# Attention weights times V: two batches of three chunk pairs in a step instead of three of two

## The chip, the cores and the metric

One Trainium2 chip, one NeuronCore. The metric is the time of one execution on the device in microseconds (us). The core has five engines with queues of their own: TensorE (PE; its weight loads are shown as PEld), VectorE (DVE), ScalarE (ACT), GpSimd (POOL) and SyncE (SP), which here only issues DMAs. ScalarE issues some DMAs too (ACTq). The engines order themselves by semaphores.

## The reference

The input x is 16 sequences of 256 positions of 128 values. Three layers are added to it:

```
x = x + 0.5 * moe(layernorm(x))
x = x + attention(layernorm(x))
x = x + 0.5 * moe(layernorm(x))
```

The change is in the attention, which for each sequence and each of 16 heads of 8 values computes

```
q, k, v = x@Wq, x@Wk, x@Wv            c = cumsum(log_sigmoid(x@Wf))
scores  = q k^T * 8**-0.5 + c_i - c_j, masked to j <= i
out     = softmax(scores) @ v ;  result = out @ Wo
```

## The kernel before

The three layers run one after another. The middle of the run is the attention: a software pipeline with one sequence per step and six parts (`j` = 0 to 5) in each step. In one step TensorE works for five sequences at different stages; three matter here. `S` is sequence s, whose scores are computed and whose row maxima VectorE finds (L794). `X` is sequence s-1: its scores are computed again, turned (keys on the partitions), with the maxima folded in (L901), and ScalarE takes the exponential out of PSUM (L733, written to `a_weights`). `T` is sequence s-2, whose output is finished. There are 12 score groups in a step, two in each part: groups 0 to 3 by L881, 4 to 11 by two matmuls of L886, each closed by a mask matmul of L889. There are 12 turned groups too, two in each part. Two turned groups make a *chunk pair* `k` = 0 to 5, which is the unit of `times_v`.

`times_v` (L904 to L916) multiplies a chunk pair of exponentials with V. It is 8 matmuls of 128 columns whose weights are 32 columns wide: four of them use four column groups of the array side by side and write 32 partitions each of an output bank. Every matmul with fp32 operands leaves two rows in the trace, so two chunk pairs appear as "x32". All other work of TensorE uses the array whole. Chunk pairs 0 and 1 make the first half of the queries (output bank 0), 2 to 5 the second (bank 1).

Around it in a step, in TensorE's own order (each part begins with two score groups):

- part 0: the maxima of the second half of X are transposed (L930); turned groups 0, 1
- part 1: V of the next sequence (L960); turned groups 2, 3; a batch of `times_v`
- part 2: the normalised x of a later sequence is transposed (L967); turned groups 4, 5; forget gate (L1008)
- part 3: the maxima of the first half of S are transposed (L930); turned groups 6, 7; the second output of T is turned (L925); a batch of `times_v`; q and k of a later sequence (L1011, L1012)
- part 4: turned groups 8, 9; the attention output of T is transposed (L991)
- part 5: turned groups 10, 11; the first output of X is turned (L925); output projection of T (L997); a batch of `times_v`

ScalarE copies results out of PSUM: the output bank for L925 (`copy_out`, L738), the forget gate (L755), the transposed attention output (L784, for L997); it computes two exponentials in each part (L733), and in parts 0 and 3 sends the maxima to their rows with two DMAs (L725) that stand between the two exponentials. VectorE has two row maxima in each part (L794), and in part 5 also L860 and L864 (the cumulative sum), L822 and L824 (division by the sum of the weights), L871 (adds the projection to x). GpSimd masks the diagonal of the exponentials.

Score group p needs the row maximum of group p-2, which reads the same bank; turned group n needs the exponential of group n-2. The steps s = 2 to 13 have all stages. In the first and last ones some are missing, and from s = 15 on parts of the next layer stand between the attention's.

Of the kernel before, what the change touches and what calls it, by code (L numbers as in the profile page):

```python
# [17 lines left out]
def at_least(eng, sem, value):  # L18

    if isinstance(value, int) and value <= 0:  # L20
        return
    eng.wait_ge(sem, value)
# [443 lines left out]
def attention_layer(nc, ctx, c, made, banks, x_all, S_LEN, before):  # L466
# [249 lines left out]
    def scalar(act):  # L716
        def copy_max(i, s, t):
            act.wait_ge(max_t_ready, i * 2 + t + 1)
            at_least(act, max_in[t], i * 16 * 2)
            nc.scalar.activation(max_t[t][:, :], side_bank[0:2 * H, 0:P], ACT.Copy).then_inc(max_copied, 1)  # L720

        def send_max(i, s, t):
            act.wait_ge(max_copied, i * 2 + t + 1)
            for k in range(2):
                act.dma_start(raw(q_rows[s % 3])[KR + k:KR + k + 1, :, t * P:(t + 1) * P],  # L725
                              raw(max_t[t])[k * H:(k + 1) * H, :]).then_inc(max_in[t], 16)

        def exp(i, s, n):
            act.wait_ge(wt_ready, i * 12 + n + 1)
            if n % 2 == 0:  # L730
                at_least(act, av_done, i * 6 + n // 2 - 5)
            half = 4 * (n % 2)
            nc.scalar.activation(weights[n // 2][:, half:half + 4, :].rearrange("p h n -> p (h n)"),  # L733
                                 wt_bank[n % 2][:, :], ACT.Exp).then_inc(wt_exp, 1)

        def copy_out(i, s, t):
            act.wait_ge(av_done, i * 6 + (6 if t else 2))
            nc.scalar.activation(out_t[:, t], out_bank[t][:, 0:2 * P], ACT.Copy).then_inc(out_copied, 1)  # L738

        def part(i, s, j):  # L740
            S, X, T = 0 <= s < NSEQ, 0 <= s - 1 < NSEQ, 0 <= s - 2 < NSEQ
            V, F, n = 0 <= s + 1 < NSEQ, 0 <= s + 2 < NSEQ, i + 3
            if j == 0 and X:
                copy_max(i - 1, s - 1, 1)
            if j == 2 and V:
                act.wait_ge(v_ready, i + 2)
                at_least(act, av_done, (i - 1) * 6)
                nc.scalar.activation(v_sb[(s + 1) % 3][:, :, 0:3:2, 0:HD],
                                     side_bank[:, 0:2 * D].rearrange("p (n w d) -> p n w d", w=2, d=HD),
                                     ACT.Copy).then_inc(v_copied, 1)  # L750
            if j == 3 and S:
                copy_max(i, s, 0)
            if j == f_part(s) + 1 and F:
                act.wait_ge(f_ready, n)
                nc.scalar.activation(f[:, :], proj_bank[0:H, 0:N], ACT.Copy).then_inc(f_copied, 1)  # L755
            if j == f_part(s) + 2 and F:
                act.wait_ge(qk_ready, n)
                at_least(act, q_stored, (n - 1) * 16 * 3)
                at_least(act, k_stored, (n - 1) * 16 * 3)
                nc.scalar.activation(q_parts[:, 0, :], q_ps, ACT.Copy, scale=SCALE)  # L760
                nc.scalar.activation(k_parts[:, 0, :], k_ps, ACT.Copy).then_inc(qk_hi_done, 1)
            if j == 2 and F:
                act.wait_ge(xt_ready, n)
                nc.scalar.activation(xt[:, :], proj_bank[:, 0:N], ACT.Copy).then_inc(xt_copied, 1)
            if X:
                exp(i - 1, s - 1, 2 * j)
            if j == 0 and X:
                send_max(i - 1, s - 1, 1)
            if j == 3 and S:
                send_max(i, s, 0)  # L770
            if X:
                exp(i - 1, s - 1, 2 * j + 1)
            if j == 4 and X:
                copy_out(i - 1, s - 1, 0)
            if j == 2 and T:
                copy_out(i - 2, s - 2, 1)
            if j == f_part(s) + 2 and F:
                act.wait_ge(neg_abs_done, n)
                nc.scalar.activation(exp_f[:, :], neg_abs[:, :], ACT.Exp).then_inc(exp_done, 1)
                act.wait_ge(exp_done, n)  # L780
                nc.scalar.activation(log_f[:, :], exp_f[:, :], ACT.Ln, bias=1.0).then_inc(log_done, 1)
            if j == 4 and T:
                act.wait_ge(attn_t_ready, i - 1)
                nc.scalar.activation(attn_t[:, :], side_bank[:, 0:N], ACT.Copy).then_inc(attn_t_copied, 1)  # L784
        return part
# [88 lines left out]
    def tensor(pe):  # L874
# [29 lines left out]
        def times_v(i, s, k):  # L904

            pe.wait_ge(wt_exp, i * 12 + 2 * k + 2)
            pe.wait_ge(wt_causal, i * 6 + k + 1)
            if k == 0:
                at_least(pe, attn_done, i * 2 - 1)
            if k == 2:  # L910
                at_least(pe, attn_done, i * 2)
            b, w = s % 3, weights[k]
            for half in range(2):
                for g in range(NG):
                    u, t, jt = (2 * k + half, 0, 0) if k < 2 else (k - 2, 1, half)
                    last = nc.tensor.matmul(out_bank[t][32 * g:32 * (g + 1), u // 2 * P:(u // 2 + 1) * P],  # L916
                                            v_sb[b][:, jt * H // 2 + 2 * g + u // 2, u % 2:u % 2 + 2, :].rearrange("p a c -> p (a c)"),
                                            w[:, 4 * half + g, :], start=jt == 0 and u == 0, stop=jt == t and u % 2 == 1,
                                            skip_group_check=True)
            last.then_inc(av_done, 1)  # L920
# [12 lines left out]
        def part(i, s, j):  # L933
            S, X, T = 0 <= s < NSEQ, 0 <= s - 1 < NSEQ, 0 <= s - 2 < NSEQ
# [63 lines left out]
                                            start=True, stop=True)  # L998
                last.then_inc(proj_ready, 1)
            if j == 1 and T:  # L1000
                times_v(i - 2, s - 2, 4)
                times_v(i - 2, s - 2, 5)
            if (j == 3 or j == 5) and X:
                times_v(i - 1, s - 1, j - 3)
                times_v(i - 1, s - 1, j - 2)
            if j == f_part(s) and F:
                pe.wait_ge(xt_copied, n)
                nc.tensor.matmul(proj_bank[0:H, 0:N], c["Wf"][:, :], xt[:, :], start=True, stop=True).then_inc(f_ready, 1)  # L1008
# [113 lines left out]
```

## Time and profile before

| | us |
|---|---|
| median of 3 runs (lowest, highest) | 469.72 (466.66, 469.98) |
| the profiled execution's own time | 468.03 |
| its span | 465.9 |
| PE, PEld busy | 404.1 (87%), 287.6 (62%) |
| DVE, ACT, POOL busy | 362.4 (78%), 278.5 (60%), 249.7 (54%) |

The span is cut from the first to the last row of the trace. The three layers show in the page's 40 slices as about 0 to 115 us, 115 to 370 us (attention) and the rest. Busy shares say which engine is nearly full; what a moved instruction is worth is read in one step of the attention, row by row: a row gives the start, the length, the engine, the line and the tiles, and in brackets how long the engine idled ahead of it and for whom. Starts of TensorE's rows are exact to some hundredths of a microsecond, their ends are modelled, so distances are taken from start to start.

### The profile page before, as it was taken

The numbers are of one execution on the slowest core, as the hardware profiler recorded it, in microseconds if no ns is written. First come the engines' busy times: TensorE is split into PE (matmuls) and PEld (weight loads), VectorE is DVE, ScalarE is ACT, GpSimd is POOL, SyncE is SP. The second block draws the span as 40 slices with busy tenths as digits, with TensorE's granted clock in tenths as the row PEclk, the third lists the DMA queues.
The fourth block names the chain that finished last, engine by engine and source line by source line (L and its number), as shares of the span: only waits on it lengthen the run. The fifth ranks groups of instructions, "written<-read, shape, count | busy, mean of one in ns | idle before, by whom it ended". The sixth has DMA issues, their size and how long they took to land.

```text
span 465.9 us, 11688 instructions
## 1 busy us (share of the span) xinstructions
PE 404.1 (87%) x3280; PEld 287.6 (62%) x3296; DVE 362.4 (78%) x1284; ACT 278.5 (60%) x758; POOL 249.7 (54%) x431
## 2 busy tenths in 40 slices
PE   0778888775799999999999999999998898888884
PEld 0656666553466666666667666766765676666652
DVE  3989999986877786686677678677666458999995
ACT  4666777352275566657566566655656567667753
POOL 8976666543245544544554454454445435676654
PEclk9999999887999999999999999999999899999998
DMA  3311000035644354344535535443540000001001
GB/s 112 92 56 22 0 1 0 1 100 148 171 118 152 117 155 116 111 139 111 149 102 147 134 102 149 113 147 108 152 130 9 6 1 1 25 24 45 23 23 45
DMA packets 45792, 39.11 MB, mean 84 GB/s; under 512 B 5896, under 2 KB 42524, under 8 KB 45754
## 3 DMA queue, kind: packets, MB, share of 16 engines
q1 hardware_dynamic: 43706, 38.14, 29.0%
q10 hardware_dynamic: 2048, 0.53, 0.6%
q8 instruction: 17, 0.28, 0.3%
q14 instruction: 21, 0.17, 0.1%
HBM read 22.61 MB, written 15.20 MB: 81 GB/s over the span
## 4 chain that ended last, share of the span: by engine, by line
PE 43%; POOL 22%; issue 14%; ACT 8%; DVE 5%; DMA 2%; ACTq 2%; SPq 2%; POOLq 1%; DVEq 0%
PE bank L916 10%; POOL m_pair L217 9%; PE bank L901 8%; PE bank L886 6%; ACT a_weights L733 5%; POOL m_upper L221 4%; PE bank L889 4%; PE bank L881 4%; POOL m_rstd L229 3%; PE bank L997 2%; PE bank L1008 2%; ACTq L725 2%; PE bank L1011 2%; DVE a_neg_max L794 1%; DMA x_all<-in_L_attn_x 1%
## 5 line engine op out<-in xcount | busy, mean ns | idle before, releaser
L794 DVE TENSOR_REDUCE a_neg_max<-bank 128x2 f32<-128x512 f32 (+1 forms) x192 | 123.7, 685 | 62.6 <-PE bank L889 59.9
L673 POOL TENSOR_SCALAR_AFFINE_SELECT a_weights<-a_weights 128x512 f32<-128x512 f32 (+1 forms) x96 | 75.5, 787 | 108.7 <-ACT a_weights L733 104.0
L733 ACT ACTIVATE a_weights<-bank 128x512 f32<-128x512 f32 x192 | 107.0, 591 | 35.0 <-issue 22.0
L251 ACT ACTIVATE m_scaled<-bank,m_gates 128x128 f32<-128x128 f32 x256 | 72.3, 365 | 26.2 <-PE bank L417 26.2
L901 PE MATMUL bank<-a_q_rows,a_k_rows 106*128 106x512 f32 (+1 forms) x192 | 73.7, 451 | 4.9 <-ACT a_weights L733 4.9
L217 POOL TENSOR_TENSOR m_pair<-m_scaled 128x256 f32<-128x256 f32 x64 | 47.5, 742 | 50.8 <-ACT m_scaled L251 50.7
L294 DVE SCALAR_TENSOR_TENSOR m_lower<-bank,m_gates,m_lower 128x128 f32<-128x128 f32 x192 | 66.0, 344 | 2.3 <-issue 0.2
L886 PE MATMUL bank<-a_k_rows,a_q_rows 104*128 104x256 f32 x256 | 59.3, 335 | 0.4 <-DVE a_neg_max L794 0.4
L889 PE MATMUL bank<-a_mask,a_ident 128*128 128x256 bf16 (+1 forms) x176 | 56.2, 320 | 0.0
L916 PE MATMUL bank<-a_weights,a_v 128*32 128x128 f32 x1536 | 52.7, 279 | 0.0
L886 PEld LDWEIGHTS bank<-a_k_rows,a_q_rows 104*128 104x128 f32 x256 | 40.6, 194 | 14.5 <-DVE a_neg_max L794 10.1
L916 PEld LDWEIGHTS bank<-a_weights,a_v 128*32 128x32 f32 x1536 | 39.6, 111 | 8.9 <-issue 6.4
L416 PE MATMUL bank<-we_hi,m_xt_hi 128*128 128x512 f32 x64 | 32.1, 502 | 11.9 <-DVE m_lower L294 11.3
L901 PEld LDWEIGHTS bank<-a_q_rows,a_k_rows 106*128 106x128 f32 (+1 forms) x192 | 30.9, 193 | 13.4 <-ACT a_weights L733 11.4
L881 PE MATMUL bank<-a_k_heads,a_q_dense 104*128 104x512 f32 x64 | 31.1, 524 | 5.9 <-DMA a_k_heads<-k_stage 4.4
L720 ACT ACTIVATE a_max_t<-bank 32x128 fp32r<-32x128 f32 x32 | 8.5, 265 | 42.3 <-PE bank L930 42.3
L221 POOL TENSOR_TENSOR m_upper<-m_pair 128x128 f32<-128x128 f32 x64 | 29.6, 463 | 5.7 <-POOL m_pair L217 1.3
L889 PEld LDWEIGHTS bank<-a_mask,a_ident 128*128 128x128 bf16 x192 | 19.0, 99 | 19.4 <-issue 12.5
L275 ACT ACTIVATE m_xn<-x_all,m_shift,m_rstd 128x128 f32<-128x128 f32 (+1 forms) x64 | 26.3, 484 | 4.6 <-POOL m_shift L233 4.5
L416 PEld LDWEIGHTS bank<-we_hi,m_xt_hi 128*128 128x128 f32 x64 | 12.5, 196 | 22.6 <-DVE m_lower L294 22.1
L417 PE MATMUL bank<-we_hi,m_xt_hi 128*128 128x512 f32 x64 | 26.2, 409 | 0.0
L417 PE MATMUL bank<-we_lo,m_xt_hi 128*128 128x512 f32 x64 | 26.2, 409 | 0.0
(128 smaller groups left out, 828.5 us busy)
## 6 DMA issues: line engine op xcount, KB each, us to landing
a_k_rows<-k_stage SPq DMA_DIRECT2D x16, 416.0 KB
k_stage<-a_k_parts SPq DMA_DIRECT2D x48, 128.0 KB, 1.8
q_stage<-a_q_parts SPq DMA_DIRECT2D x48, 128.0 KB, 1.9
a_q_rows<-q_stage SPq DMA_DIRECT2D x64, 96.0 KB
a_k_heads<-k_stage SPq DMA_DIRECT2D x64, 52.0 KB
a_q_dense<-q_stage SPq DMA_DIRECT2D x16, 192.0 KB
x_all<-in_L_attn_x SPq DMA_DIRECT2D x8, 256.0 KB, 2.8
out_x<-x_all SPq DMA_DIRECT2D x8, 256.0 KB, 2.3
```

Of the source, the lines that this page charges most:

```text
L217: nc.gpsimd.tensor_tensor(pair[:, q % 2], scaled[:, q % 2, 0:2], scaled[:, q % 2, 2:4], ALU.add).then_inc(pair_done, 1)
L251: last = nc.scalar.activation(scaled[:, q % 2, j], y_high[q % 2][:, j * D:(j + 1) * D], ACT.Copy, scale=gates[:, s % 2, q, 4 + j:5 + j])
L294: nc.vector.scalar_tensor_tensor(out=lower[:, q % 2, j], in0=y_low[q % 2][:, j * D:(j + 1) * D], scalar=gates[:, s % 2, q, j:j + 1], in1=t ...
L417: last = nc.tensor.matmul(y_high[q % 2][:, :], x_part, w_part[:, H:2 * H], start=k == 0, stop=k == 2)
L673: nc.gpsimd.affine_select(out=diagonal, in_=diagonal, compare_op=ALU.is_ge, fill=0.0, base=0, pattern=[[0, heads.stop - heads.start], [1, P]],
L733: nc.scalar.activation(weights[n // 2][:, half:half + 4, :].rearrange("p h n -> p (h n)"), wt_bank[n % 2][:, :], ACT.Exp).then_inc(wt_exp, 1)
L794: nc.vector.tensor_reduce(neg_max[:, t, heads], score_bank[p % 2][:, :].rearrange("p (h n) -> p h n", n=(t + 1) * P), AX.X, ALU.max, negat ...
L881: nc.tensor.matmul(bank[:, :], q_dense[:, p, :], k_heads[:, p:H:NU, :], start=True, stop=False, skip_group_check=True)
L886: nc.tensor.matmul(bank[:, n * keys:(n + 1) * keys], q_rows[b][0:KR, h, P:N], k_rows[b][0:KR, h % NU, :], start=n == 0, stop=False, skip_g ...
L889: nc.tensor.matmul(own, ident16[:, :], mask16[:, 0:heads, :], start=False, stop=True, skip_group_check=True).then_inc(scores_ready, 1)
L901: nc.tensor.matmul(bank[:, :], k_rows[b][0:rows, u, jt * P:(jt + 1) * P], q_rows[b][0:rows, u:H:NU, t * P:(t + 1) * P], start=True, stop=T ...
L916: last = nc.tensor.matmul(out_bank[t][32 * g:32 * (g + 1), u // 2 * P:(u // 2 + 1) * P], v_sb[b][:, jt * H // 2 + 2 * g + u // 2, u % 2:u ...
```

## The change

On TensorE the three batches of two chunk pairs (of X in parts 3 and 5, of T in part 1) become two batches of three: chunk pairs 0, 1, 2 of X at the end of part 4, and 3, 4, 5 of T at the end of part 1 of the next step. On ScalarE the copy of the first output bank, which needs chunk pairs 0 and 1, moves from behind the exponentials of part 4 to ahead of those of part 5.

```diff
@@ scalar, part
+            if j == 5 and X:
+                copy_out(i - 1, s - 1, 0)
             if X:
                 exp(i - 1, s - 1, 2 * j)
...
             if X:
                 exp(i - 1, s - 1, 2 * j + 1)
-            if j == 4 and X:
-                copy_out(i - 1, s - 1, 0)
@@ tensor, part
             if j == 1 and T:
-                times_v(i - 2, s - 2, 4)
-                times_v(i - 2, s - 2, 5)
-            if (j == 3 or j == 5) and X:
-                times_v(i - 1, s - 1, j - 3)
-                times_v(i - 1, s - 1, j - 2)
+                for k in range(3, 6):
+                    times_v(i - 2, s - 2, k)
+            if j == 4 and X:
+                for k in range(3):
+                    times_v(i - 1, s - 1, k)
```

How the instructions stand in an engine's queue, in one of the steps inside the loop. `x8` is one chunk pair. ISA and REGISTER_ALU rows are waits on semaphores and their values. First TensorE, part 3, between L925 and q and k:

```order
 L925 MATMUL bank<-ident,a_out_t 128x128 x2
-L907 ISA
-L22 REGISTER_ALU
-L916 MATMUL bank<-a_weights,a_v 32x128 x8
-L907 REGISTER_ALU
-L916 MATMUL bank<-a_weights,a_v 32x128 x8
 L1011 MATMUL bank<-a_xt,a_wq_dgu 128x256
 L1012 MATMUL bank<-a_xt,a_wk_dgu 128x256
```

The batch is gone from between the turned output and q. TensorE, end of part 4 and start of part 5:

```order
 L901 MATMUL bank<-a_q_rows,a_k_rows 128x512
 L991 MATMUL bank<-ident,a_attn 128x128 x2
+L907 ISA
+L22 REGISTER_ALU
+L916 MATMUL bank<-a_weights,a_v 32x128 x8
+L907 REGISTER_ALU
+L916 MATMUL bank<-a_weights,a_v 32x128 x8
+L907 REGISTER_ALU
+L916 MATMUL bank<-a_weights,a_v 32x128 x8
 L22 REGISTER_ALU
 L886 MATMUL bank<-a_k_rows,a_q_rows 128x256 x2
```

Three chunk pairs now stand ahead of part 5's score groups; the two that stood at the end of part 5, behind L997, are gone in the same way. ScalarE, from the exponentials of part 4 to those of part 5:

```order
 L733 ACTIVATE a_weights<-bank 128x512
+L779 ACTIVATE a_exp_f<-a_neg_abs 16x256
+L781 ACTIVATE a_log_f<-a_exp_f 16x256
+L784 ACTIVATE a_attn_t<-bank 128x256
 L737 REGISTER_ALU
 L738 ACTIVATE a_out_t<-bank 128x256
-L779 ACTIVATE a_exp_f<-a_neg_abs 16x256
-L781 ACTIVATE a_log_f<-a_exp_f 16x256
-L784 ACTIVATE a_attn_t<-bank 128x256
 L729 REGISTER_ALU
```

L738 now comes behind L784. VectorE's, GpSimd's and SyncE's queues are the same.

## Rows read from the trace of the kernel before

**Rows 1.** L784, what it is and who waited for it, 150 to 340 us

```profile
L784 ACT ACTIVATE a_attn_t<-bank x12: 356/356/357, 154.8 to 335.6; 128x256 f32<-128x256 f32 x12
  PE bank L997: 4.6, 12
```

**Rows 2.** Timeline of TensorE: start us, us, engine line op out<-in xcount [idle before <-releaser]

```profile
224.79 0.40 PE L881 MATMUL bank<-a_k_heads,a_q_dense 104*128 104x512 f32 x1
...
226.10 0.48 PE L901 MATMUL bank<-a_q_rows,a_k_rows 109*128 109x512 f32 x1
226.80 0.50 PE L901 MATMUL bank<-a_q_rows,a_k_rows 109*128 109x512 f32 x1 [0.22 <-ACT a_weights L733]
...
228.24 0.51 PE L886 MATMUL bank<-a_k_rows,a_q_rows 104*128 104x256 f32 x2
...
231.29 0.27 PE L930 MATMUL bank<-ident,a_max_parts 128*32 128x128 f32 x1
...
231.87 0.38 PE L925 MATMUL bank<-ident,a_out_t 128*128 128x128 f32 x2
232.19 1.08 PE L916 MATMUL bank<-a_weights,a_v 128*32 128x128 f32 x32
233.20 0.70 PE L1011 MATMUL bank<-a_xt,a_wq_dgu 128*128 128x256 f32 x2
...
234.81 0.71 PE L901 MATMUL bank<-a_q_rows,a_k_rows 106*128 106x512 f32 x2
235.35 0.38 PE L991 MATMUL bank<-ident,a_attn 128*128 128x128 f32 x2
235.49 0.48 PE L886 MATMUL bank<-a_k_rows,a_q_rows 104*128 104x256 f32 x2
...
236.07 0.50 PE L886 MATMUL bank<-a_k_rows,a_q_rows 104*128 104x256 f32 x2
...
237.01 0.39 PE L925 MATMUL bank<-ident,a_out_t 128*128 128x128 f32 x2
237.79 0.71 PE L997 MATMUL bank<-wo,a_attn_t 128*128 128x128 f32 x4 [0.40 <-ACT a_attn_t L784]
238.44 1.08 PE L916 MATMUL bank<-a_weights,a_v 128*32 128x128 f32 x32
239.45 0.97 PE L881 MATMUL bank<-a_k_heads,a_q_dense 104*128 104x512 f32 x2
...
241.24 0.39 PE L881 MATMUL bank<-a_k_heads,a_q_dense 104*128 104x512 f32 x1
...
241.59 0.50 PE L881 MATMUL bank<-a_k_heads,a_q_dense 104*128 104x512 f32 x1
```

**Rows 3.** Timeline of VectorE in the same step, same columns

```profile
228.91 1.29 DVE L794 TENSOR_REDUCE a_neg_max<-bank 128x2 f32<-128x512 f32 x2 [2.16 <-PE bank L889]
...
237.11 1.28 DVE L794 TENSOR_REDUCE a_neg_max<-bank 128x2 f32<-128x512 f32 x2
...
238.30 0.40 DVE L860 SCALAR_TENSOR_TENSOR a_log_sig<-a_f,a_log_f 16x256 f32<-16x256 f32 x1
...
240.25 1.29 DVE L794 TENSOR_REDUCE a_neg_max<-bank 128x4 f32<-128x512 f32 x2
```

**Rows 4.** Timeline of ScalarE and its DMA issues (ACTq), same step

```profile
231.86 0.36 ACT L755 ACTIVATE a_f<-bank 16x256 f32<-16x256 f32 x1
...
231.98 0.52 ACTq L725 DMA_DIRECT2D a_q_rows<-a_max_t  x1
...
232.52 0.93 ACTq L725 DMA_DIRECT2D a_q_rows<-a_max_t  x1
...
233.56 0.60 ACT L733 ACTIVATE a_weights<-bank 128x512 f32<-128x512 f32 x1 [0.88 <-issue]
```

**Rows 5.** Timeline of TensorE and of ScalarE in part 4, behind the twelve steps

```profile
348.25 0.38 PE L991 MATMUL bank<-ident,a_attn 128*128 128x128 f32 x2
...
346.86 0.60 ACT L733 ACTIVATE a_weights<-bank 128x512 f32<-128x512 f32 x1 [0.67 <-issue]
```

## The prediction

> **What bounds the kernel now.** I looked for the stretch with L916 first. L784 runs once in each full attention step, 12 times from 154.8 to 335.6 us [rows 1]: eleven periods of 16.44 us, so these steps are 42% of the span and all alike. They hold nearly all of the moved work; I walk through one of them.
>
> In that step [rows 2] TensorE is the engine that sets the pace: hardly a row has an idle time before it. Still it waits in four places. Score group 1 of part 5 (L886 at 236.07) waits for VectorE's row maxima. L997 starts 0.78 us after the start of L925, though two transposes ahead of the next work take only 0.14 elsewhere (L991 at 235.35, L886 at 235.49); it waits for L784 on ScalarE, in each of the 12 steps [rows 1]. The second L901 of part 1 (226.80) starts 0.70 after the first and waits for ScalarE's exponentials, which stand behind DMA issues. And the second score group of part 1 (241.59) waits for the first maximum of the step. So TensorE is first and VectorE close behind: its rows from 237.11 to 240.25 have no gap at all [rows 3].
>
> I cut the step in two at places that the change leaves alone. **Half B** is from the first score group of part 5 (L886 at 235.49) to the first of part 1 of the next step (L881, 241.24): 5.75 us. **Half A** is the rest, 224.79 to 235.49: 10.70 us [rows 2].
>
> **Half B after the change.** It loses the batch at 238.44. That batch takes 1.01 us to the next start (239.45), and entering it costs 0.18: L925 to L916 is 0.32 (231.87 to 232.19), L991 to L886 0.14, both after two transposes. So 1.19 us goes. The wait of L997 goes too, about 0.6 of its 0.78: L784 is queued right behind exponentials of part 4, and TensorE now comes over 1 us later to it. The wait at 236.07 goes for the same reason, about 0.2. TensorE alone would need 5.75 - 1.19 - 0.6 - 0.2 = 3.8 us [rows 2].
>
> But VectorE is late next. Between part 5's score groups and L881 at 241.24 it has two row maxima, L860, L864, L822, L824, L871 and the next step's first maximum, without which L881 may not write its bank. The first maximum starts 0.67 after its L886 where a batch stands ahead (228.24 to 228.91) [rows 2, 3]; from there to the next step's first maximum is 3.14 (237.11 to 240.25); two maxima are 0.60 apart (237.11 to 238.30 is two), one lasts 0.69 (1.29 less 0.60); and L881 follows its maximum by 0.05 (241.54 to 241.59) [rows 2, 3]. The sum is 0.67 + 3.14 + 0.69 + 0.05 = 4.55. Until now the batch at 238.44 covered this chain. Half B goes from 5.75 to 4.55, **-1.20**, and about 0.75 of it is a new wait of TensorE at L881.
>
> The copy of the first output moves from behind part 4's exponentials to ahead of part 5's (L738 before L733). It needs the first two thirds of the new batch, and its reader L925 stands behind that batch, two score groups and two L901; behind it on ScalarE the exponentials would not start sooner anyway. I take it at nothing. Its cover is the third chunk of the batch and two score groups, some 1.2 us; without it, it would cost its own 0.4.
>
> **Half A after the change.**
> - The second score group of part 1 waits for the second maximum: 0.60 after the first instead of 0.35 (241.24 to 241.59): **+0.25**.
> - The second L901 of part 1 no longer waits, since TensorE reaches it later for the line above and for the wait in half B. Unhindered, a pair of L901 takes 0.54 to the next start (234.81 to 235.35), and 0.25 of it is the second one's (226.80 to 227.23, where a batch follows, less the entry of 0.18 that is worked out above); so they are 0.29 apart instead of 0.70: **-0.41** [rows 2].
> - The batch of part 1 gets a third chunk pair. Bounds: half of the 1.01 us that two take, 0.51, and 0.41, half of what is left without some 0.2 for entering and leaving. I take 0.44, since the fixed part is seen in the entry of 0.18: **+0.44**.
> - The batch of part 3 goes. From L925 to L1011 is 1.33 (231.87 to 233.20). L1011 reuses the bank that L755 reads until 232.22, so it starts at 232.27, 0.40 after L925; its first matmul is 0.1 shorter without a batch ahead. Together **-1.03** [rows 2, 4].
> - Part 4 gets a batch of three: 0.18 + 1.01 + 0.44 = **+1.63**.
> - TensorE now comes to part 4 1.03 earlier, but the exponential that releases its second L901 does not: ScalarE issues two sends first (0.52 and 0.93 us), and the exponential runs from 233.56 to 234.16 [rows 4]. L991 follows that L901 by 0.25, so it can start at 234.46; without this wait it would at 234.32. So 0.14 where the second send takes 0.93, nothing where it is shorter: **+0.08**.
>
> Half A: 0.25 - 0.41 + 0.44 - 1.03 + 1.63 + 0.08 = **+0.96**. The step: -1.20 + 0.96 = **-0.24 us**. Twelve steps give -2.9. The other engines' work is the same in number and form, and POOL's and SP's queues keep their order; SP's loads for the next step follow the scores and shift with them.
>
> **The ends.** The step before the twelve (no output projection yet) saves a switch, -0.3. In the steps behind them there is no L1011, so TensorE reaches the second L901 of part 4 1.19 earlier: in the step of 348.25, L991 would come at 347.06 instead of 348.25, but the exponential ends at 347.46 and allows 347.76: a wait of 0.7 against a saved switch of 0.35 [rows 5]. Two such steps: +0.7. The last two steps merge two batches into one: -0.4. Ends: 0. Sum **-2.9 us** against 468.03, the profiled execution's own time. That one is 1.7 below the median of the three runs (469.72), and the mean of the four is 468.6; I start from that mean and put the forecast at **465.7**.
>
> **A rule weighed.** The rows make a batch dearer by its entry (0.18) and its exit (0.13, what 1.01 leaves over two times 0.44, and 0.1 on an L1011 behind it), so one batch less in a step saves about 0.35; that is in the sums above. The Trainium skill, "TensorE: Matmul & The Clock Gate", The mechanism, says that a weight load overlaps with matmuls in flight only when its row group differs. By that rule full-height loads never overlap, in a batch or out of it, and leaving a batch costs nothing special; it is the second rival below. The 0.14 against 0.32 before L886 and L916 speaks against it.
>
> **Rivals.**
> 1. *The waits overlap better than I have them* (0.20). For it: L1011 may start before L755 is wholly done, the exponential behind the sends is often earlier, and a step's VectorE chain may start 0.1 sooner. With these (0.1 + 0.08 + 0.1, and 0.07 for two third chunks at their low end) the step gains 0.59 and the kernel 7.1: 461.5, from 468.6 as before. Against it: VectorE's chain of 3.14 is all busy time.
> 2. *Entering and leaving cost the same anywhere* (0.15). Then the saved 0.35 does not exist, the step is 0.11 longer, the kernel 1.3: 469.9. The waits would only have changed places.
> 3. *ScalarE's sends hold part 4* (0.10). The chain from L930 (231.29) over two sends and the exponential to L991 is already 0.14 too long. If both sends take 0.93, it is 0.55 too long, and since the new batch stands behind that L901, half A grows by 0.55 instead of 0.08. From a wait of 0.32 there the change loses; at 0.55 the step is 0.23 longer, the kernel 2.8: 471.4. For it: the two sends differ by 0.41 in one row pair [rows 4]. Against it: only DMA issues of SP at the same time can explain this, and their number does not grow.
>
> My forecast's own case has the rest, 0.55, and its own range is 463.5 to 468.
>
> **Numbers.** About 1% (4.7 us) is what a measurement here can tell from no change. Below that by 1% is most of rival 1 and a tenth of the forecast's case: faster 0.24. Slower by over 1% is half of rival 3 and some of rival 2: 0.09. Within 1%: 0.67. The range that leaves out 2 in 10 is 461.0 to 470.5.
>
> **What would show it.** In the changed profile: a period of L784 near 16.2; L997 without idle time before it; no wait on L784; an idle time of 0.6 to 0.9 before the L881 of part 1, released by L794; L1011 some 0.4 behind L925; L916 rows of x48, with about 1.45 us to the next start; the second L901 of part 1 0.3 after the first. The forecast is wrong if the wait before L881 is absent or over 1.1, or if the L901 of part 4 waits for ScalarE by more than 0.3.

## The result, and the profile after

| | before | after |
|---|---|---|
| median of 7 runs each (lowest, highest), us | 467.25 (465.03, 469.98) | 472.7 (469.86, 475.04) |
| ratio, 95% interval | | 1.0115 (1.0081 to 1.015) |
| profiled execution, its span, its granted clock | 468.03, 465.9, 0.978 | 469.86, 467.7, 0.983 |

The change makes the kernel slower by 1.15%, 5.4 us. The forecast of 465.7 is wrong, and 472.7 lies outside its range (461.0 to 470.5). The two profiled spans differ by only 1.8 us: TensorE's mean granted clock was 0.978 of full speed in the one execution and 0.983 in the other. So the traces are compared below only where both stretches have the full clock, and for each kernel the table of experiments also gives its time at one granted clock.

The page of the kernel after, its busy times:

```profile
PE 396.4 (85%) x3296; PEld 284.3 (61%) x3296; DVE 363.3 (78%) x1284; ACT 279.7 (60%) x758; POOL 250.2 (53%) x431
```

TensorE is busy for 7.7 us less than before (396.4 against 404.1) in a span that is no shorter, and 6.4 us of them lie between 152 and 338 us, where both executions had the full clock (178.9 against 172.5): the change did free TensorE, and the time went into waits. Which ones, the waits of 130 to 340 us say (engine, line, waited for: us in total, times, longest), with the row of L784:

```profile
L784 ACT ACTIVATE a_attn_t<-bank x12: 357/358/359, 152.8 to 335.7; 128x256 f32<-128x256 f32 x12
```
```profile
PE bank L930 <- DVE x_all L871: 11.8, 12, 1.2
```

L784 now has a period of (335.7 - 152.8)/11 = 16.63 us; it was 16.44 [rows 1], and 16.2 was forecast. L997's wait is gone, as forecast. But the new wait does not stand at L881 of part 1. It stands at L930 of part 0, about 1.0 us in each of the 12 steps, and is for L871. TensorE in one step:

```profile
226.58 0.50 PE L901 MATMUL bank<-a_q_rows,a_k_rows 109*128 109x512 f32 x1 [0.23 <-ACT a_weights L733]
227.01 1.52 PE L916 MATMUL bank<-a_weights,a_v 128*32 128x128 f32 x48
228.46 0.50 PE L886 MATMUL bank<-a_k_rows,a_q_rows 104*128 104x256 f32 x2
...
232.09 0.38 PE L925 MATMUL bank<-ident,a_out_t 128*128 128x128 f32 x2
232.49 0.70 PE L1011 MATMUL bank<-a_xt,a_wq_dgu 128*128 128x256 f32 x2
...
234.10 0.71 PE L901 MATMUL bank<-a_q_rows,a_k_rows 106*128 106x512 f32 x2
234.65 0.38 PE L991 MATMUL bank<-ident,a_attn 128*128 128x128 f32 x2
234.96 1.52 PE L916 MATMUL bank<-a_weights,a_v 128*32 128x128 f32 x48
236.41 0.50 PE L886 MATMUL bank<-a_k_rows,a_q_rows 104*128 104x256 f32 x2
...
237.92 0.61 PE L997 MATMUL bank<-wo,a_attn_t 128*128 128x128 f32 x4
238.29 0.48 PE L881 MATMUL bank<-a_k_heads,a_q_dense 104*128 104x512 f32 x1
...
240.44 0.28 PE L930 MATMUL bank<-ident,a_max_parts 128*32 128x128 f32 x1 [0.98 <-DVE x_all L871]
...
241.25 0.40 PE L881 MATMUL bank<-a_k_heads,a_q_dense 104*128 104x512 f32 x1
...
241.57 0.54 PE L881 MATMUL bank<-a_k_heads,a_q_dense 104*128 104x512 f32 x1
...
242.55 0.48 PE L901 MATMUL bank<-a_q_rows,a_k_rows 109*128 109x512 f32 x1
243.27 0.49 PE L901 MATMUL bank<-a_q_rows,a_k_rows 109*128 109x512 f32 x1 [0.25 <-ACT a_weights L733]
```

L930 writes into the side bank, out of which L871 on VectorE still reads the projection; L952 is the wait for that (`proj_added`). Before, the batch at 238.44 [rows 2] kept TensorE from coming here early. Now it comes early and stands still. The chain of waits of the same step shows what hangs on L930 (start us, us, what):

```profile
239.79 0.42 DVE x_all L871
...
240.44 0.28 PE bank L930
...
241.29 0.57 ACT a_weights L733
241.90 0.61 ACTq L725
242.62 0.61 ACT a_weights L733
```

From L930 the path goes over the first L901 and its exponential, the second send of the maxima (L725) and the second exponential to the second L901 of part 1, behind which the batch stands. This path has a length of its own: L930 to that L901 is 240.44 to 243.27, 2.83 us. However early TensorE becomes free in between, it gains nothing. So a step goes as far as L871 on VectorE lets it, then along this path, and then through 9.83 us of TensorE's rows, almost without a wait (226.58 to 236.41).

### The profile page after: what moved, and what is told of

It reads as the page before. It is cut to its first block, busy times and chain, and to the rows that moved or that the text cites. A ratio compares the mean times of both kernels' runs of the same rounds, so it can differ in the third digit from the quotient of the medians.

```text
span 467.7 us, 11707 instructions
## 1 busy us (share of the span) xinstructions
PE 396.4 (85%) x3296; PEld 284.3 (61%) x3296; DVE 363.3 (78%) x1284; ACT 279.7 (60%) x758; POOL 250.2 (53%) x431
## 3 DMA queue, kind: packets, MB, share of 16 engines
HBM read 22.61 MB, written 15.20 MB: 81 GB/s over the span
## 4 chain that ended last, share of the span: by engine, by line
PE 36%; POOL 22%; issue 16%; DVE 12%; ACT 5%; DMA 2%; ACTq 2%; SPq 2%; POOLq 1%; DVEq 0%
POOL m_pair L217 9%; PE bank L916 9%; PE bank L901 8%; PE bank L886 6%; POOL m_upper L221 5%; ACT a_weights L733 4%; DVE a_neg_max L794 4%; PE bank L889 3%; POOL m_rstd L229 3%; ACTq L725 2%; PE bank L1008 2%; PE bank L1011 2%; DMA x_all<-in_L_attn_x 1%; PE bank L881 1%; PE bank L930 1%
## 5 line engine op out<-in xcount | busy, mean ns | idle before, releaser
L901 PE MATMUL bank<-a_q_rows,a_k_rows 106*128 106x512 f32 (+1 forms) x192 | 73.4, 450 | 7.1 <-ACT a_weights L733 6.9
L889 PE MATMUL bank<-a_mask,a_ident 128*128 128x256 bf16 (+1 forms) x192 | 62.7, 327 | 0.0
L886 PE MATMUL bank<-a_k_rows,a_q_rows 104*128 104x256 f32 x256 | 57.0, 332 | 0.4 <-DVE a_neg_max L794 0.4
L886 PEld LDWEIGHTS bank<-a_k_rows,a_q_rows 104*128 104x128 f32 x256 | 40.3, 192 | 14.5 <-DVE a_neg_max L794 8.0
L916 PE MATMUL bank<-a_weights,a_v 128*32 128x128 f32 x1536 | 48.6, 275 | 0.0
L916 PEld LDWEIGHTS bank<-a_weights,a_v 128*32 128x32 f32 x1536 | 40.0, 110 | 6.7 <-issue 6.1
L901 PEld LDWEIGHTS bank<-a_q_rows,a_k_rows 106*128 106x128 f32 (+1 forms) x192 | 31.1, 193 | 15.6 <-ACT a_weights L733 13.4
L881 PE MATMUL bank<-a_k_heads,a_q_dense 104*128 104x512 f32 x64 | 31.4, 533 | 6.4 <-DMA a_k_heads<-k_stage 6.3
L417 PE MATMUL bank<-we_hi,m_xt_lo 128*128 128x512 f32 x64 | 26.2, 409 | 0.0
```

The source lines that it names most:

```text
L417: last = nc.tensor.matmul(y_high[q % 2][:, :], x_part, w_part[:, H:2 * H], start=k == 0, stop=k == 2)
L886: nc.tensor.matmul(bank[:, n * keys:(n + 1) * keys], q_rows[b][0:KR, h, P:N], k_rows[b][0:KR, h % NU, :], start=n == 0, stop=False, skip_g ...
L889: nc.tensor.matmul(own, ident16[:, :], mask16[:, 0:heads, :], start=False, stop=True, skip_group_check=True).then_inc(scores_ready, 1)
L901: nc.tensor.matmul(bank[:, :], k_rows[b][0:rows, u, jt * P:(jt + 1) * P], q_rows[b][0:rows, u:H:NU, t * P:(t + 1) * P], start=True, stop=T ...
```

## Experiments

The first theory from the two traces, theory A: the loss in the twelve steps comes from L930, which L871 holds. Against it stand the rivals of the prediction, that entering and leaving a batch costs nothing special (then the step is 0.11 longer than before from that alone) or that ScalarE's sends hold part 4, and further that the moved copy costs something. In the expectations these rivals are B. Theory C is that the steps behind the twelve lose by themselves as well; its rival D says that L930 is all.

All ratios are to the kernel before. "Period" is that of L784 over the same twelve steps of the profiled execution. The last column is read from a line through the kernel's own executions, time against granted clock, at a clock of 0.982. For the kernel before, 81 executions give 0.34 us less for each 0.001 more of clock. The error of such a reading is about 0.1 us for the kernel before and 0.2 to 0.6 for the others, which have 4 to 12 executions each.

| kernel | median us | ratio (95%) | period us | us at clock 0.982 |
|---|---|---|---|---|
| before | 467.25 | 1 | 16.44 | 467.5 |
| after | 472.7 | 1.0115 (1.0081 to 1.015) | 16.63 | 471.5 |
| after, L930 in another bank | 468.41 | 0.9998 (0.9964 to 1.0032) | 16.17 | 466.4 |
| after, L871 ahead of the division | 468.51 | 1.0008 (0.9975 to 1.0041) | 16.36 | 467.4 |
| after, first batch in part 3 | 490.8 | 1.048 (1.0434 to 1.0526) | 18.45 | 491.1 |
| before, a fourth batch | 472.63 | 1.0103 (1.0041 to 1.0165) | 16.77 | 471.8 |
| after, copy at its old place | 472.8 | 1.0096 (1.0061 to 1.0131) | 16.64 | 472.1 |
| after, old parts for the last sequences | 469.47 | 1.0051 (1.0026 to 1.0076) | 16.66 | 469.5 |
| after, sends of part 3 later | 471.42 | 1.0104 (1.0073 to 1.0134) | 16.61 | 470.2 |
| after, L930 in another bank, old parts at the end | 468.09 | 0.9998 (0.996 to 1.0035) | 16.21 | 464.5 |
| before, L930 in another bank | 466.74 | 0.9956 (0.9925 to 0.9986) | 16.21 | 465.2 |
| after, L930 in another bank, sends later | 463.83 | 0.9929 (0.9901 to 0.9957) | 16.12 | 463.2 |
| before, sends later | 459.29 | 0.9847 (0.9822 to 0.9873) | 15.96 | 460.0 |
| the same, L784 earlier, L930 in another bank | 458.22 | 0.979 (0.9736 to 0.9843) | 15.85 | 459.4 |

### L930 in another bank

In part 0 L930 writes into the bank of q and k; the wait for L871 moves behind it, to V's product.

```diff
 def turn_max:
-    nc.tensor.transpose(side_bank[0:2 * H, 0:P], ...
+    dst = proj_bank if t == 1 and s <= NSEQ - 3 else side_bank
+    nc.tensor.transpose(dst[0:2 * H, 0:P], ...
 part 0:
-                at_least(pe, proj_added, i - 2)
+                if s - 1 <= NSEQ - 3:
+                    pe.wait_ge(qk_lo_done, (i + 2) * 2)
+                else:
+                    at_least(pe, proj_added, i - 2)
 part 1, ahead of V:
+                    at_least(pe, proj_added, i - 2)
```

> The changed kernel, but the maxima's transposition of part 0 (L930) writes the bank of q and k, which is free then, so it no longer waits for L871 (VectorE's add, the last of its chain in part 5); the V product of part 1 waits for L871 instead. Theory A (the loss is the wait of L930 for L871: 1.36 us of idle in each step, and the sends and the exponential behind L930 pass it on to the batch of part 1): L930 starts 0.9 us earlier, the step goes from 16.63 to about 16.2 us, some 5 us less than the changed kernel, ratio to the kernel before 0.99 to 1.00. Rival B (the two batches of three themselves, or ScalarE's sends before the second exponential of part 4, cost it): the step stays at 16.6, ratio about 1.01.

TensorE in that kernel (L930 is L932 here, L881 is L882), from the end of part 5 on:

```profile
235.48 0.94 PE L882 MATMUL bank<-a_k_heads,a_q_dense 104*128 104x512 f32 x2
...
236.85 0.28 PE L932 MATMUL bank<-ident,a_max_parts 128*32 128x128 f32 x1 [0.19 <-POOL a_max_parts L686]
...
238.35 0.51 PE L882 MATMUL bank<-a_k_heads,a_q_dense 104*128 104x512 f32 x1 [0.60 <-DVE a_neg_max L795]
```

The turned maxima stand 1.37 behind the score group instead of 2.15, the second L902 of part 1 (L901 elsewhere) waits for nothing (the pair is 0.63 long, 239.88 to 240.51), and now the wait is where the forecast had put it: at L882 of part 1, for the maximum, 0.60. The period is 16.17, against the forecast's 16.2. Median and time at equal clock fall by 4.3 and 5.1 us. Theory A holds: with this wait gone the loss in the twelve steps is gone, and half B is 4.58 us on average over them, for the 4.55 of the forecast. (L930 is itself held next, by GpSimd's L686, up to 0.19 us as in the row at 236.85.) That the period meets the forecast is in part luck, as the same edit in the kernel before shows further below.

### L871 ahead of the division

The same wait, shortened from VectorE's side: L822 and L824, 0.46 us (239.33 to 239.79), go behind L871.

```diff
-            if j == 5 and X:
-                normalise(i - 1, s - 1, 0)
             ... L871 ...
+            if j == 5 and X:
+                normalise(i - 1, s - 1, 0)
```

> The changed kernel, but on VectorE in part 5 the division L822, L824 stands behind the add L871 instead of ahead of it; nothing else. Theory A: L871 ends 0.46 us earlier, L930 starts as much earlier, the step is 16.2 to 16.3 us, ratio to the kernel before about 1.00. Rival B: no change, 1.01.

The period fell by 0.27 to 16.36. L930 still waits for the add (L869 here), 0.66 instead of 0.98:

```profile
238.61 0.28 PE L930 MATMUL bank<-ident,a_max_parts 128*32 128x128 f32 x1 [0.66 <-DVE x_all L869]
```

The wait can be shortened in steps, and the period follows it.

### The first batch in part 3

```diff
-            if j == 4 and X:
+            if j == 3 and X:
                 for k in range(3):
```

> The changed kernel, but the batch of chunk pairs 0, 1, 2 stands in part 3 ahead of q and k instead of in part 4; two batches of three as before. Theory A: the wait of L930 for L871 stays at about 1.4 us, but L1011 no longer waits for L755 (0.25) and the exponential behind the sends is no longer early, so the step is about 16.35 us, ratio 1.00. Rival B, form 1 (a batch of three in itself is what costs): step 16.6, 1.01. Rival B, form 2 (the batch behind the sends' exponential is what costs): step 16.3 as well, but with executions that scatter less.

```profile
226.89 0.64 PE L916 MATMUL bank<-a_weights,a_v 128*32 128x128 f32 x16 [1.10 <-DVE a_attn L824]
...
232.06 0.44 PE L925 MATMUL bank<-ident,a_out_t 128*128 128x128 f32 x2 [0.62 <-ACT a_out_t L738]
```

The third chunk pair writes output bank 1, which L824 still reads for T, so TensorE stands for 1.10 us inside the batch; 5.2 us later L925 waits for the copy. The step is 1.8 us longer than in the kernel after; these two waits are 1.7. The expectation of 16.35 missed, and as a test between the theories the run is worth nothing, because it adds waits that neither is about. It does show that a batch of three in part 3 has to wait for T's division.

### A fourth batch in the kernel before

Chunk pair 1 of part 3 is multiplied behind q and k instead of beside chunk pair 0. The work is the same, the batches are 1, 1, 2 and 2.

```diff
-            if (j == 3 or j == 5) and X:
-                times_v(i - 1, s - 1, j - 3)
-                times_v(i - 1, s - 1, j - 2)
+            if j == 3 and X:
+                times_v(i - 1, s - 1, 0)
             ... q and k ...
+            if j == 3 and X:
+                times_v(i - 1, s - 1, 1)
```

> The kernel before, but in part 3 the matmuls L1011 and L1012 stand between chunk pairs 0 and 1 instead of behind them, so a step has four batches instead of three. If entering and leaving the column groups costs about 0.35 us each time and TensorE sets the pace: step 16.75 instead of 16.42, 4 to 5 us more, ratio 1.010. If it costs the same anywhere: no change, 1.00.

```profile
232.59 0.38 PE L925 MATMUL bank<-ident,a_out_t 128*128 128x128 f32 x2
232.90 0.65 PE L916 MATMUL bank<-a_weights,a_v 128*32 128x128 f32 x16
...
234.01 0.59 PE L1014 MATMUL bank<-a_xt,a_wk_dgu 128*128 128x256 f32 x2
234.54 0.64 PE L916 MATMUL bank<-a_weights,a_v 128*32 128x128 f32 x16
235.11 0.50 PE L886 MATMUL bank<-a_k_rows,a_q_rows 104*128 104x256 f32 x2
```

Here L916 to L1013 (233.48) and L916 to L886 are 0.58 and 0.57: one chunk pair takes this to the next start, two take 1.01 [rows 2] and three 1.45: 0.44 each and 0.14 beside. The entries are 0.31 behind L925 and 0.53 behind L1014, against 0.14 and 0.25 to a whole-array L886 at these places. The period grew by 0.33. So a switch costs about what the prediction took for it, 0.35, and its second rival falls. A narrow weight load alone does not cost this: L930 (128*32) and L1008 (128*16) do not fill the array either, and L901 follows L930 by 0.03 in part 3 (231.29 to 231.32). The Trainium skill, "TensorEngine Tiling (Array Packing)", Key Properties, says that changing the tiling mode drains TensorE; with these entries and this period the trace agrees in that the switch costs time.

### The copy at its old place

```diff
-            if j == 5 and X:
-                copy_out(i - 1, s - 1, 0)
             ... exponentials ...
+            if j == 4 and X:
+                copy_out(i - 1, s - 1, 0)
```

> The changed kernel, but the copy of the first output (L738) at its old place on ScalarE, behind the exponentials of part 4, where it now waits for the second chunk pair of the new batch; nothing else. Taken at nothing in the prediction: if that is right, no change to the changed kernel (ratio to the kernel before 1.01), L784 later by some 0.5 us but still ahead of L997. If the place of the copy is part of the loss, 1.00 or 1.02.

Period 16.64 and ratio 1.0096; the kernel after has 16.63 and 1.0115, and the intervals overlap. The move of the copy costs and brings nothing that these runs can tell, as the prediction took it.

### The last steps

Behind the twelve, L784 of the kernel after stands at 335.72, 350.28, 365.79, 379.66 and 387.68: distances 14.56, 15.50, 13.87, 8.02, together 51.96. Before's own profile has a stretch of half clock here. The kernel with a fourth batch has before's order in these steps, since no q and k are left between which it could differ, and it had the full clock: 13.88, 14.97, 12.80, 7.43, together 49.08, 2.9 us less. But that is not the loss. The change itself moved L784 inside a step: to the next L886 of part 2 it is 8.32 us in the kernel after (335.72 to 344.04) and was 7.00 before (335.58 to 342.58). In the last step, in which only T is left, nothing is moved, so the four distances take in these 1.3 us as well. A fair measure needs rows ahead of which both kernels have done the same work: the first L886 of part 2, behind the batch that ends T, and the very last L784. First the kernel after, then the one with a fourth batch:

```profile
344.04 0.50 PE L886 MATMUL bank<-a_k_rows,a_q_rows 104*128 104x256 f32 x2
...
387.68 0.39 ACT L784 ACTIVATE a_attn_t<-bank 128x256 f32<-128x256 f32 x1
```
```profile
345.63 0.50 PE L886 MATMUL bank<-a_k_rows,a_q_rows 104*128 104x256 f32 x2
...
387.71 0.39 ACT L784 ACTIVATE a_attn_t<-bank 128x256 f32<-128x256 f32 x1
```

That is 43.64 against 42.08: the last steps cost about 1.6 us, 0.5 up to the L886 of part 2 in the next step (358.58 and 359.67) and 1.1 behind it, where the prediction had +0.3 for them. Part 4 of the first of them, after:

```profile
347.96 0.47 PE L901 MATMUL bank<-a_q_rows,a_k_rows 106*128 106x512 f32 x1
349.25 0.50 PE L901 MATMUL bank<-a_q_rows,a_k_rows 109*128 109x512 f32 x1 [0.82 <-ACT a_weights L733]
349.59 0.38 PE L991 MATMUL bank<-ident,a_attn 128*128 128x128 f32 x2
```

L901 to L991 is 1.63 instead of 0.55 (234.10 to 234.65): 1.08 where I had taken 0.7. And two steps further, first with the old order (the kernel with a fourth batch), then after:

```profile
378.50 0.98 PE L901 MATMUL bank<-a_q_rows,a_k_rows 106*128 106x512 f32 x2 [0.28 <-ACT a_weights L733]
```
```profile
378.14 0.99 PE L901 MATMUL bank<-a_q_rows,a_k_rows 106*128 106x512 f32 x2 [1.29 <-ACT a_weights L733]
...
379.28 1.52 PE L916 MATMUL bank<-a_weights,a_v 128*32 128x128 f32 x48
```

Without score groups TensorE has to wait for ScalarE ahead of L901 anyway. The batch of part 3 used to fill this hole: L925 to L901 is 1.67 us with the batch between them (376.83 to 378.50) and 1.68 without it (376.46 to 378.14). Now the hole is empty, and three chunk pairs are paid for in full behind L991.

The test keeps the old parts and the old place of the copy for the last three sequences:

```diff
-            if j == 4 and X:
+            if (j == 3 or j == 5) and X and s >= NSEQ - 2:
+                times_v(i - 1, s - 1, j - 3)
+                times_v(i - 1, s - 1, j - 2)
+            if j == 4 and X and s < NSEQ - 2:
                 for k in range(3):
```

> The changed kernel up to the sequence of step 13; for the last three sequences (steps 14 to 17) the three batches and the copy stand where they stood before. Theory C (the second part of the loss lies in the last steps: there is no L1011, so the second L901 of part 4 comes early and waits for the exponential behind ScalarE's two sends, and the batch of three stands behind it): the last four distances of L784 go from 14.56, 15.50, 13.87, 8.02 back to about 13.9, 15.0, 12.8, 7.4, 2.9 us less than the changed kernel, ratio to the kernel before about 1.005; the steady step stays at 16.6. Rival D (the chain from L871 over L930 is the whole loss): the ratio stays at 1.01.

The four distances became 15.20, 14.95, 12.80 and 7.43, together 50.38, so 1.6 us less; the first keeps the 1.3 by which L784 comes back to its old place. From the L886 of part 2 (345.11) to the last L784 (387.17) is 42.06, the 42.08 of the old order: all of the 1.6 us came back. At equal clock the kernel gains 2.0, and its interval (1.0026 to 1.0076) lies wholly below that of the kernel after. The ends are the second cause. The 2.9 us of the expectation missed, since they were read from L784 alone; its ratio of 1.005 came by luck, as these executions had somewhat more clock (median 0.982 against 0.980).

### The sends of part 3 later

If the exponential behind the sends is what part 4 of the last steps waits for, both sends can be put behind both exponentials of part 3.

```diff
-            if j == 3 and S:
-                send_max(i, s, 0)
             if X:
                 exp(i - 1, s - 1, 2 * j + 1)
+            if j == 3 and S:
+                send_max(i, s, 0)
```

> The changed kernel, but in part 3 ScalarE issues the two sends of the maxima behind both exponentials instead of between them; nothing else. Theory C: the second L901 of part 4 no longer waits in the last steps (1.1, 1.1 and 1.2 us in steps 14, 15, 16), about 3 us less, ratio about 1.005, the steady step unchanged at 16.6. Rival D: no change, 1.01.

```profile
347.37 0.74 PE L901 MATMUL bank<-a_q_rows,a_k_rows 106*128 106x512 f32 x2
...
347.95 0.38 PE L991 MATMUL bank<-ident,a_attn 128*128 128x128 f32 x2
...
351.23 0.61 PE L997 MATMUL bank<-wo,a_attn_t 128*128 128x128 f32 x4
...
352.28 0.47 PE L881 MATMUL bank<-a_k_heads,a_q_dense 104*128 104x512 f32 x1 [0.44 <-issue]
```

The wait is gone (L901 to L991 0.58), but L881 then starts 1.05 behind L997 instead of 0.37 (237.92 to 238.29 in a step of the twelve). What it waited for the trace does not name; L881 of part 0 stands behind the loads of its rows. From part 2 of step 14 to that of step 15 it is 14.16 us (343.46 to 357.62), for 14.54 after and 14.04 in the old order, so 0.4 of the 0.5 us lost there came back; behind that this execution has half clock. At equal clock 1.3 us were gained, with an error of half that and an interval that overlaps the one of the kernel after, where I had expected 3: the expectation missed.

### Both causes taken away

> The changed kernel with both remedies: L930 of part 0 in the bank of q and k, and the last three sequences with the three batches where they stood. If the loss has these two parts and they add up (1.0115 less 0.0117 less 0.0064): ratio 0.993 to 0.996, step 16.17. If they overlap: 1.00.

The median did not go below that of the kernel with L930 free alone, and the expectation missed. The granted clock says why. Windows of this kernel (window, us, busy time and count of each engine, granted clock, DMA share, GB/s):

```profile
370.00:375.00 5.00, 5.00 (x26) 4.16 (x29) 1.38 (x14) 3.87 (x10) 2.32 (x4) 0.50 0.00 0
375.00:380.00 5.00, 5.00 (x56) 3.64 (x52) 2.21 (x10) 2.81 (x7) 1.28 (x2) 0.64 0.00 2
```

In the last attention steps TensorE ran at 1.2 GHz for a good part of 365 to 380 us (0.50 is that level, 1.00 is 2.4 GHz; the window from 365 to 370 has 0.84). The kernel with the old parts at the end alone had 1.00 in all three windows. The median clock of its executions was 0.9725. On its line the kernel stands at 464.5 for a clock of 0.982, 7.0 below the kernel after, close to the 5.1 of the one cause and the 2.0 of the other together. That figure is an extrapolation beyond most of its executions, good to 0.4 us. Why these kernels are granted less clock there stays open.

### L930 in another bank, in the kernel before

The same edit as the first, without the change.

> The kernel before with the same move of L930 into the bank of q and k as in e1. Theory A: with three batches L871 ends just ahead of L930's turn, so L930 does not wait for it and nothing changes: step 16.4, ratio 1.00. If moving L930 saves time by itself, whatever the batches: step 16.0 to 16.2, ratio 0.99.

I had expected nothing, and it gained: 0.9956, period 16.21. So L871 already held L930 before the change, which the trace's brackets do not show: L930 at 240.49 had no wait written on it, but VectorE's next row starts at 240.25 [rows 3], hence L871 ended just ahead of it. What gives the hold away is the row behind, first before, then with L930 free:

```profile
240.49 0.27 PE L930 MATMUL bank<-ident,a_max_parts 128*32 128x128 f32 x1
240.68 0.72 PE L901 MATMUL bank<-a_q_rows,a_k_rows 109*128 109x512 f32 x2
```
```profile
239.42 0.27 PE L932 MATMUL bank<-ident,a_max_parts 128*32 128x128 f32 x1
239.44 0.71 PE L902 MATMUL bank<-a_q_rows,a_k_rows 109*128 109x512 f32 x2
```

L901 starts 0.19 to 0.23 us behind L930 in eight of the twelve steps before, and 0.02 to 0.03 in all twelve with L930 free. From the mask matmul ahead of L930 to L901 it is 0.42 on average before and 0.26 then, so the hold is 0.16 of the 0.23 that a step gains; I did not follow the rest.

This also corrects the reading of the first experiment. Freeing L930 gains 0.46 a step with the change and 0.23 without it, and with L930 free two batches (16.17) and three (16.21) have nearly the same period. So by itself the change is worth 0.04 a step, not the 0.24 of the forecast; the other 0.2 are about what freeing L930 gains in the kernel before, a gain the forecast did not know of. That is an estimate from the four periods. What shows is that with the change and L930 free TensorE waits for the maximum instead (0.60 in the row at 238.35).

### The sends later, with and without the change

Sends behind both exponentials, in part 0 too: once with the change and L930 free, once in the kernel before.

> The changed kernel with both causes taken away: L930 of part 0 in the bank of q and k (no wait for L871), and in parts 0 and 3 the sends behind both exponentials. Theories A and C together: step 16.0 to 16.2, the last steps as before the change or shorter, 463 us, ratio 0.985 to 0.990. If the two causes are not all: ratio 0.995 to 1.00.

> The kernel before with three batches, and in parts 0 and 3 the sends behind both exponentials. If the 0.41 us by which the second L901 of part 1 waits for the exponential behind the sends is on TensorE's path: step 16.05 instead of 16.44, 4 us less, ratio 0.990. If another wait takes its place at once (the maxima land later and the next L901 waits for them, or VectorE): 1.00.

The first came to 463.83 us, a period of 16.12 and a ratio of 0.9929, between the two cases of its expectation. The second gained more than its first case had. The kernel before with its sends later, start of part 1:

```profile
221.06 0.60 ACT L733 ACTIVATE a_weights<-bank 128x512 f32<-128x512 f32 x1 [0.20 <-PE bank L901]
...
221.56 0.59 ACT L733 ACTIVATE a_weights<-bank 128x512 f32<-128x512 f32 x1
...
222.31 0.71 PE L901 MATMUL bank<-a_q_rows,a_k_rows 109*128 109x512 f32 x2
222.95 1.08 PE L916 MATMUL bank<-a_weights,a_v 128*32 128x128 f32 x32
```

The two exponentials start 0.50 apart instead of 1.33 (241.29 to 242.62), and the L901 pair goes through without a wait: 0.64 to the batch, where it was 1.13 (226.10 to 227.23) [rows 2]. This kernel, without the change, is the faster one: 0.9847, 7.5 us less at equal clock. With the change and L930 free the same edit only comes to 0.9929.

### The best version found

The last, L784 right behind the exponentials of part 4, and L930 in the other bank:

> The kernel before with three batches and the sends behind both exponentials (459.3 us), and now also L784 directly behind the exponentials of part 4 and L930 of part 0 in the bank of q and k. L997 then no longer waits for L784 (0.6 us). If TensorE sets the pace: step 15.4, ratio 0.970. If VectorE's chain between the score groups of part 5 and the next step's first maximum is next, as it is in the changed kernel: only 0.25 of it is gained, step 15.7, ratio 0.978 to 0.982.

```profile
221.24 0.50 PE L882 MATMUL bank<-a_k_heads,a_q_dense 104*128 104x512 f32 x1 [0.18 <-DVE a_neg_max L795]
```

458.22 us, ratio 0.979 (0.9736 to 0.9843). L997 no longer waits, and its place is taken by L882 of part 1, which waits for VectorE's maxima; at equal clock only 0.6 us lie between this and the version before it, whose intervals overlap.

## Why the prediction was wrong, by its own steps

The terms of one step, in the two steps shown (starts of rows after, against rows 2):

| term | predicted | measured |
|---|---|---|
| half B (L886 to L881) | -1.20 | 241.25 - 236.41 = 4.84, so -0.91 |
| second score group of part 1 | +0.25 | 0.32 for 0.35: -0.03 |
| L901 pair of part 1 | -0.41 | 0.72 for 0.70: +0.02 |
| third chunk pair in part 1 | +0.44 | 1.45 for 1.01: +0.44 |
| batch of part 3 gone | -1.03 | L925 to L1011 0.40 for 1.33: -0.93 |
| batch of part 4 | +1.63 | L991 to L886 1.76 for 0.14: +1.62 |
| L901 of part 4 | +0.08 | 0.55 for 0.54: +0.01 |
| a step | -0.24 | +0.22, by the period +0.19 |

The twelve steps are not quite alike, as the prediction had them: single periods are 16.07 to 16.63 before and 16.05 to 16.98 after. Over all twelve half B is 5.71 before and 4.77 after, -0.94.

- **The step that failed is "VectorE is late next".** That VectorE's chain would end half B was right, and so was its length: L886 to the end of L871 is 0.67 + 3.12 (237.08 to 240.20). I asked for the first maximum and L881 behind it. But L871 stands ahead of the maximum in VectorE's queue, and L930 ahead of L881 in TensorE's, with the wait of L952 for it in front. This waiter is reached first, and the handover to it takes 0.23 us (240.21 to 240.44); from there to L881 is another 0.81. I wrote no term for L930's place.
- **What hangs on L930 was missed with it.** Half B is 0.29 longer than forecast. The exponentials and sends of parts 0 and 1 start from L930 too, so the -0.41 at the second L901 never came: L930 to that L901 is 2.83 after and was 2.78 before (240.49 to 243.27). I had taken the wait at 226.80 [rows 2] as one that TensorE would reach later; it moves along with L930. Of the +0.25 nothing came either, which gives part of it back. From L886 to that L901 the prediction's terms give 7.78 - 1.20 + 0.25 - 0.41 = 6.42; it was 6.86. These 0.44, 12 times, are 5.3 us.
- **TensorE's own work was sized rightly in sum**: from the second L901 of part 1 to part 5's L886 the terms give 0.44 - 1.03 + 1.63 + 0.08 = +1.12, and 8.69 became 9.83, +1.14. The 0.1 that L1011 should have been shorter did not appear.
- **Ends: mis-sized.** The prediction had +0.7 and -0.4 behind the twelve steps, together +0.3; it was +1.6, by rows ahead of which the same work is done. The first two of these steps wait behind the sends by 1.1 each (347.96 to 349.59, 363.40 to 365.10, less 0.55) and not by 0.7; in the third the old batch had stood in a hole where it was free, so the merged batch saved nothing: from part 2 of the third step on it was +0.3 where I had -0.4. The -0.3 for the step ahead of the twelve is not shown either way, since the profiled executions differ in granted clock there.
- **Rivals.** Rival 2 fell by the fourth batch. Rival 3 gave 471.4, close to what came, but its wait does not exist in the twelve steps (L901 to L991 0.55); it exists in the last ones. Its time came out by another mechanism. Its counter-argument, that only SP's issues could lengthen a send, is not shown: SP was issuing during both sends, the one of 0.52 and the one of 0.93. Rival 1 is further off. None of the three had the L930 of part 0 in it.
- **Signs named for being wrong**: the wait ahead of L881 is absent, one of the two that the prediction named. L1011 at 0.40, x48 with 1.45, L997 without a wait came as written; the second L901 of part 1 at 0.3 behind the first (0.72) and the period of 16.2 did not.

The sum: 0.19 in each of twelve steps is 2.3, the ends are 1.6, together 3.9. At equal clock the loss is 4.0, with an error of 0.4. The medians differ by 5.4; the rest goes with the granted clock, which was 0.980 in the median of the seven executions after, while a time of 467.25 stands for some 0.983 on the line of the kernel before. Why the changed kernel was granted less stays open.

## What to carry to other kernels

When a batch of work is taken away, list every wait in the queue behind it that its time has covered, also those which show no idle time now, and take the first one that the late engine's chain reaches, not the one whose wait was seen last; then follow what starts from that instruction on other engines, because a wait in its wake moves along with it. Work that stands where its engine would wait is free, and the same work one place further on costs its full time, so the last steps of a pipeline, where a stage is missing, need a walk of their own. Compare two executions at equal granted clock before believing the difference of their spans, and measure a stretch only between rows ahead of which both kernels have done the same work: L784, which the change had moved, made a loss of 1.6 us look like 2.9.

## What the runs showed of the hardware

- Going into 32-column groups and back cost 0.33 us in a step of 16.4, with the same matmuls.
- From the end of VectorE's read of a bank (L871) to TensorE's write of it (L930) was 0.24 us in the first eight of the twelve steps after and 0.10 in the last four; from a maximum to the score group that waits for it 0.06 (238.29 to 238.35 with L930 free). Why they differ is open.
- Two DMA issues between two activations of ScalarE hold the second back: their starts were 1.33 us apart with the sends between them and 0.50 with the sends behind. That alone was worth 1.5% here.
- Executions of the kernel before spread from 464.6 to 471.6 us, at mean granted clocks from 0.989 to 0.965, and the time went with the clock: 0.34 us for each 0.001.
